# A stage between two graph layers: one pass over seven batches, or three phases over all of them, with the clear and one normalisation on ScalarE

## The diff under test

The Python loops now unroll all batches. The first phase divides, adds the input, takes the moments, and, one batch behind, prepares the scale and the negated mean times scale; ScalarE applies both as a per-partition scale and bias, and VectorE multiplies by gamma and adds beta two batches behind. The second phase is Gelu on ScalarE, and the addition of the input and the second moments on VectorE. The third is the second square root, the second normalisation and the store. ScalarE clears a seventh of the accumulator after each Gelu but the last, and the last seventh after the second square roots. The rows come in three pieces (7, 14 and 28 tiles) instead of two (7 and 42), and gamma and beta are loaded behind the first piece. Everything works in place in `sums` and `x_all`.

```diff
--- before.py
+++ after.py
@@ -1649,30 +1649,42 @@
         sb, ps, sem = scope(nc, ctx)
         x_all = sb("x_all2", [P, NODE_TILES, D])
         sums = sb("sums2", [P, NODE_TILES, AROW])
-        y = tiles_of(sb("y2", [P, BN])[:])
-        act_out = tiles_of(sb("gelu2", [P, BN])[:])
         gamma, beta = sb("gamma2", [P, D]), sb("beta2", [P, D])
         best_all, score, small = sb("best_all", [P, 1]), sb("score2", [P, 1]), sb("small2", [P, 1])
-        den, inv = sb("den2", [P, BT]), sb("inv2", [P, BT])
-        norm_a, norm_b = Norm(sb, sem, "norm2a"), Norm(sb, sem, "norm2b")
+        den, inv = sb("den2", [P, NODE_TILES]), sb("inv2", [P, NODE_TILES])
+        stats = sb("stats2", [P, BT, 6])
+        moments = [sb(f"moments2{k}", [P, NODE_TILES, 2]) for k in range(2)]
+        std = [sb(f"std2{k}", [P, NODE_TILES]) for k in range(2)]
         deg = ps("deg2", [P, NODE_TILES])
         params, best_ok, score_ok, small_ok, small_link = (
             sem(n) for n in ("params", "best_ok", "score_ok", "small_ok", "small_link"))
-        deg_mm, link, in_gelu, gelu_ok, x2_ok, stored = (
-            sem(n) for n in ("deg_mm", "link", "in_gelu", "gelu_ok", "x2_ok", "stored"))
-        first_in, rest_in, cleared = sem("first_in"), sem("rest_in"), sem("cleared")
+        deg_mm, link, x2_ok, stored, cleared = (sem(n) for n in ("deg_mm", "link", "x2_ok", "stored", "cleared"))
+        var_ok, std_ok = [sem("var_a"), sem("var_b")], [sem("std_a"), sem("std_b")]
+        root_ok, normed, shifted, gelu_ok = (sem(n) for n in ("root_ok", "normed", "shifted", "gelu_ok"))
+        away = sb("away2", [P, NODE_TILES])
+        pieces = (slice(0, BT), slice(BT, 3 * BT), slice(3 * BT, NODE_TILES))
+        piece_of = (0, 1, 1, 2, 2, 2, 2)
+        piece_in = [sem(f"piece_in{k}") for k in range(len(pieces))]
         block = ctx.enter_context(nc.Block())
+
+        def rows_of(i):
+            return slice(BT * i, BT * i + BT)
 
         @block.sync
         def _(sp):
-            sp.dma_start(gamma[:], row_of(w["L1_gnn_ln_gamma"])).then_inc(params, 16)
-            sp.dma_start(beta[:], row_of(w["L1_gnn_ln_beta"])).then_inc(params, 16)
-            gather_tiles(sp, sh, sums, AROW, x_all, sh.x1, first_in, rest_in)
-
-            @each_batch(sp)
-            def _(i):
+            by_tile = sh.acc[0:WIN, :].rearrange("p (c q f) -> p c q f", q=4, f=AROW)
+            x1 = sh.x1.rearrange("(c p) f -> p c f", p=P)
+            for k, tiles in enumerate(pieces):
+                for q in range(4):
+                    sp.dma_start(sums[WIN * q:WIN * q + WIN, tiles, :],
+                                 by_tile[:, tiles, q, :]).then_inc(piece_in[k], 16)
+                sp.dma_start(x_all[:, tiles, :], x1[:, tiles, :]).then_inc(piece_in[k], 16)
+                if k == 0:
+                    sp.dma_start(gamma[:], row_of(w["L1_gnn_ln_gamma"])).then_inc(params, 16)
+                    sp.dma_start(beta[:], row_of(w["L1_gnn_ln_beta"])).then_inc(params, 16)
+            for i in range(BATCHES):
                 sp.wait_ge(x2_ok, i + 1)
-                sp.dma_start(batch_rows(sh.x2, i), x_all[:, bass.ds(i * BT, BT), :]).then_inc(stored, 16)
+                sp.dma_start(batch_rows(sh.x2, i), x_all[:, rows_of(i), :]).then_inc(stored, 16)
             sp.wait_ge(stored, 16 * BATCHES)
 
         @block.gpsimd
@@ -1680,12 +1692,6 @@
             pool.partition_all_reduce(best_all[:], sh.best[:], P, bass.bass_isa.ReduceOp.max
                                       ).then_inc(best_ok, 1)
 
-            pool.wait_ge(deg_mm, 1)
-            pool.wait_ge(first_in, GATHERED)
-            pool.wait_ge(rest_in, GATHERED)
-            pool.memset(sh.acc[:], 0.0).then_inc(cleared, 1)
-            pool.wait_ge(cleared, 1)
-
         @block.tensor
         def _(pe):
 
@@ -1696,15 +1702,44 @@
 
         @block.scalar
         def _(act):
+            def roots(k, i):
+                act.wait_ge(var_ok[k], i + 1)
+                act.activation(std[k][:, rows_of(i)], moments[k][:, rows_of(i), 1], ACT.Sqrt,
+                               bias=sh.eps[:, 0:1]).then_inc(std_ok[k], 1)
+
             act.wait_ge(score_ok, 1)
             act.activation(small[:], score[:], ACT.Exp, bias=sh.minus_shift[:, 0:1]).then_inc(small_ok, 1)
-
-            @each_batch(act)
-            def _(i):
-                norm_a.scalar(act, sh, i)
-                act.wait_ge(in_gelu, i + 1)
-                act.activation(act_out, y, ACT.Gelu).then_inc(gelu_ok, 1)
-                norm_b.scalar(act, sh, i)
+            def centre_and_scale(i):
+
+                act.wait_ge(root_ok, i + 1)
+                for c in range(BT * i, BT * i + BT):
+                    ins = act.activation(sums[:, c, 0:D], sums[:, c, 0:D], ACT.Identity,
+                                         bias=away[:, c:c + 1], scale=std[0][:, c:c + 1])
+                ins.then_inc(normed, 1)
+
+            def clear(k):
+
+                cols = slice(k * BW * AROW, (k + 1) * BW * AROW)
+                act.copy(sh.acc[:, cols], sh.zero[:, 0:1].to_broadcast([P, BW * AROW])).then_inc(cleared, 1)
+
+            roots(0, 0)
+            for i in range(1, BATCHES):
+                roots(0, i)
+                centre_and_scale(i - 1)
+            centre_and_scale(BATCHES - 1)
+            act.wait_ge(deg_mm, 1)
+            for landed in piece_in:
+                act.wait_ge(landed, GATHERED)
+            for i in range(BATCHES):
+                y = sums[:, rows_of(i), 0:D]
+                act.wait_ge(shifted, i + 1)
+                act.activation(y, y, ACT.Gelu).then_inc(gelu_ok, 1)
+                if i < BATCHES - 1:
+                    clear(i)
+            for i in range(BATCHES):
+                roots(1, i)
+            clear(BATCHES - 1)
+            act.wait_ge(cleared, BATCHES)
 
         @block.vector
         def _(v):
@@ -1715,30 +1750,80 @@
             v.wait_ge(small_ok, 1)
             once.then(v.tensor_scalar(small[:], small[:], 1e-6, None, op0=ALU.mult))
             v.wait_ge(deg_mm, 1)
-            once.then(v.tensor_copy(sh.weight_sum[:], deg[:]))
-            v.wait_ge(params, 32)
-
-            @each_batch(v)
-            def _(i):
-                chain = Chain(v, link, i, 6 + 2 * NORM_LINKS)
-                v.wait_ge(first_in if isinstance(i, int) else rest_in, GATHERED)
-                out, x_rows = sums[:, bass.ds(i * BT, BT), :], x_all[:, bass.ds(i * BT, BT), :]
-                chain.then(v.tensor_scalar(den[:], out[:, :, D], small[:, 0:1], None, op0=ALU.add))
-                chain.then(v.reciprocal(inv[:], den[:]))
+            v.tensor_copy(sh.weight_sum[:], deg[:])
+            chain = Chain(v, link)
+
+            def moments_of(k, i, y):
+
                 for j in range(BT):
-                    ins = v.scalar_tensor_tensor(out=y[:, j, :], in0=out[:, j, 0:D],
-                                                 scalar=inv[:, j:j + 1], in1=x_rows[:, j, :],
+                    ins = v.bn_stats(stats[:, j, :], y[:, j, :])
+                chain.then(ins)
+                for j in range(BT):
+                    ins = v.bn_aggr(moments[k][:, BT * i + j, :], stats[:, j, :])
+                chain.then(ins)
+                v.sem_inc(var_ok[k], 1)
+
+            def divide_and_add(i):
+
+                rows = rows_of(i)
+                v.wait_ge(piece_in[piece_of[i]], GATHERED)
+                chain.then(v.tensor_scalar(den[:, rows], sums[:, rows, D], small[:, 0:1], None, op0=ALU.add))
+                chain.then(v.reciprocal(inv[:, rows], den[:, rows]))
+                for c in range(BT * i, BT * i + BT):
+                    ins = v.scalar_tensor_tensor(out=sums[:, c, 0:D], in0=sums[:, c, 0:D],
+                                                 scalar=inv[:, c:c + 1], in1=x_all[:, c, :],
                                                  op0=ALU.mult, op1=ALU.add)
                 chain.then(ins)
-                norm_a.vector(v, chain, y, i)
+                moments_of(0, i, sums[:, rows, 0:D])
+
+            def invert_root(k, i):
+
+                v.wait_ge(std_ok[k], i + 1)
+                chain.then(v.reciprocal(std[k][:, rows_of(i)], std[k][:, rows_of(i)]))
+
+            def prepare(i):
+
+                rows = rows_of(i)
+                invert_root(0, i)
+                v.scalar_tensor_tensor(out=away[:, rows], in0=moments[0][:, rows, 0], scalar=-1.0,
+                                       in1=std[0][:, rows], op0=ALU.mult, op1=ALU.mult).then_inc(root_ok, 1)
+
+            def scale_and_shift(i):
+
+                y = sums[:, rows_of(i), 0:D]
+                v.wait_ge(normed, i + 1)
                 chain.then(v.tensor_tensor(y, y, bcast_mid(gamma[:], BT), ALU.mult))
-                chain.then(v.tensor_tensor(y, y, bcast_mid(beta[:], BT), ALU.add))
-                v.sem_inc(in_gelu, 1)
+                v.tensor_tensor(y, y, bcast_mid(beta[:], BT), ALU.add).then_inc(shifted, 1)
+
+            def add_input(i):
+
+                rows = rows_of(i)
```

(29 more changed lines are left out.)

## What the kernel has to compute

```python
x = _layernorm(x + _L1_gnn_ref(x, edge_index, ...), axis=-1)
# inside _L1_gnn_ref:
denom = jax.ops.segment_sum(attn, dst, num_segments=n) + 1e-06
weights = attn / denom[dst]
messages = h[src] * weights[:, None]
agg = jax.ops.segment_sum(messages, dst, num_segments=n)
out = _layernorm(agg + node_states, ln_gamma, ln_beta)
return jax.nn.gelu(out, approximate=False)
```

## The kernel as it stood

| what | value |
| --- | --- |
| median of 3 runs | 9037.5 us (9031.83 to 9040.36) |
| the profiled execution | 9052.77 us, span 9051.0 us |
| granted TensorE clock, mean | 0.603 |
| VectorE busy | 4723.2 us (52%) |
| ScalarE busy | 1864.0 us (21%) |
| GpSimd busy | 6285.3 us (69%) |
| TensorE busy | 5043.9 us (56%) |
| first batch of the stage on VectorE | starts at 4528.77 us of the span |
| next edge stage, first transfer | starts at 4680.37 us |

### Profiler output for the unedited kernel

One profiled execution on the slowest core, in us unless ns is written; L12 is line 12 of the kernel. 1 busy time (PEld: TensorE's weight loads), 2 busy tenths in 40 slices (PEclk: granted clock), 3 DMA queues, 4 the chain that ended last, 5 costly groups with the idle time before them and its releaser, 6 DMA issues. The chain is left out here.

```text
span 9051.0 us, 168502 instructions
## 1 busy us (share of the span) xinstructions
PE 5043.9 (56%) x27621; PEld 4091.4 (45%) x27622; DVE 4723.2 (52%) x17868; ACT 1864.0 (21%) x9731; POOL 6285.3 (69%) x6531
## 2 busy tenths in 40 slices
PE   4656556566755555565516666666664444444443
PEld 3545445455644444444416555565653222222222
DVE  5555555555455555555565555555544444444445
ACT  1222222222122222222124444444431000000000
POOL 2777777777177777777637777777765777777772
PEclk6555555555755555555558888888786555555555
DMA  4222222222122222222222222222222111111112
GB/s 123 63 63 63 62 63 62 63 63 59 54 64 64 64 64 64 64 64 64 59 67 67 67 67 67 67 67 67 67 74 63 53 53 53 53 53 53 53 53 76
DMA packets 417507, 575.69 MB, mean 64 GB/s; under 512 B 128223, under 2 KB 305057, under 8 KB 416677
## 3 DMA queue, kind: packets, MB, share of 16 engines
q0 software_dynamic: 208192, 443.77, 18.5%
q10 hardware_dynamic: 135531, 79.84, 2.9%
q1 hardware_dynamic: 73662, 50.94, 2.0%
HBM read 541.03 MB, written 33.08 MB: 63 GB/s over the span
## 5 line engine op out<-in xcount | busy, mean ns | idle before, releaser
L883 POOL DMA_INDIRECT rows<-table_rows,src_all x3224 | 3052.0, 947 | 994.1 <-issue 982.1
L883 POOL DMA_INDIRECT rows<-table,src_all x1612 | 1566.5, 972 | 574.2 <-issue 491.0
L883 POOL DMA_INDIRECT rows<-x,src_all x1612 | 1572.2, 975 | 491.1 <-issue 491.1
L915 DVE TENSOR_TENSOR acc<-acc,out 128x129 f32 (+2 forms) x6012 | 1686.8, 281 | 161.8 <-DVE acc L915 0.7
L2161 PE MATMUL out<-rows,S 128*32 x4008 | 919.6, 409 | 1107.9 <-SPq L902 1078.4
L2161 PEld LDWEIGHTS out<-rows,S 128*32 128x32 f32 x4008 | 564.4, 157 | 1463.1 <-issue 1338.9
L1868 PE MATMUL per_base<-S,still 128*128 128x128 f32 x4016 | 685.1, 324 | 763.5 <-issue 506.4
L1071 PE MATMUL out<-rows,S 128*128 x4008 | 1013.2, 431 | 112.4 <-DVE S L1101 69.0
L1548 PE MATMUL out<-rows,S 128*64 x4008 | 980.7, 425 | 166.2 <-DVE S L1591 112.8
L1868 PEld LDWEIGHTS per_base<-S,still 128*128 128x128 f32 x4016 | 601.4, 229 | 829.0 <-issue 686.8
L1071 PEld LDWEIGHTS out<-rows,S 128*128 128x128 f32 x4008 | 872.7, 321 | 156.1 <-issue 154.3
(11 more groups left out here) (314 smaller groups left out, 5724.4 us busy)
## 6 DMA issues: line engine op xcount, KB each, us to landing
rows<-table_rows,src_all POOLq DMA_INDIRECT x3224
types<-types_tiled ACTq DMA_DIRECT2D x506, 64.0 KB
l_rel_rows<-rel_tiled ACTq DMA_DIRECT2D x1010, 32.0 KB
rows<-table,src_all POOLq DMA_INDIRECT x1612
rows<-x,src_all POOLq DMA_INDIRECT x1612
x<-x_all SPq DMA_DIRECT2D x14, 448.0 KB, 2.7
table<-acc ACTq DMA_DIRECT2D x7, 476.0 KB, 3.2
table_rows<-table ACTq DMA_DIRECT2D x7, 476.0 KB, 3.2
```

What stands on the lines that cost most here:

```text
L883: pool.indirect_dma_start(out=rows[:, t % RING, :], out_offset=None, in_=table[:, :], in_offset=bass.IndirectOffsetOnAxis(ap=sh.src_all[:, ...
L915: ins = v.tensor_tensor(to, to, out[0:rows, m % 2, u, 0:width], ALU.add)
```

## On the chip

Change in run time: -0.5%.

The changed kernel takes 8986.98 us (median of 5 runs, 8983.86 to 8994.32), the kernel before 9037.5 us (median of 5, 9031.42 to 9043.74): 50.5 us less, a ratio of 0.995 with a 95% interval of 0.994 to 0.9961.

What follows compares the result with a forecast made beforehand. VectorE was taken to set the stage's time: 4528.8 + 92 + 5 + 6 + 2 = 4634 us for the last normalisation, 42 earlier; less 2 for stores, 40 saved, so 8998 us, range 8988 to 9011.

Steps and rivals of the forecast that it cites:

- That the stage's time is the kernel's time: Whole stage: nothing of the next stage overlaps it, so a microsecond saved here is one saved in the kernel.
- The clear on GpSimd: Second batch: VectorE's operation on 7 columns took 21.16 us during GpSimd's 21.17 us clear; without it those 21 us go.
- VectorE's work per batch: All seven batches: from 17.3 us, after removed work and waits, 13.1 us a batch remain, 92 in seven, against 121.
- The preparation of the negated mean: First normalisation: new VectorE work of about 0.2 us a batch.
- ScalarE's second phase: Second phase: Gelu and six clears of 3.8 us take ScalarE 29.5 us against VectorE's 24; 5 to 6 exposed.
- Landing: First phase: last piece of rows lands near 4552, VectorE has about 18 us of work of 23; 5 us idle.
- handovers: Between phases: table loads and handovers cost 2 us.
- stores: Third phase: stores come every 2.1 us, faster than one lands; the last may lag by 2 us.

## Afterwards

### Why the prediction fell short

**What made the kernel faster, outright.** The stage fell by 48.2 us. The largest single cause is that GpSimd's clear no longer holds up VectorE: the clear on ScalarE gave 16.8 us where it was the last part to be added (128.85 to 112.01 us), and 19.9 us as the only change to the kernel before (160.24 to 140.32). The second is that VectorE no longer waits for ScalarE's Gelu and square roots, 13.5 us in the trace before and nothing with the three phases alone. These 13.5 us are part of the 24.0 us (160.24 to 136.20) that the three phases gave together with what comes with them: unrolled batches, rows in three pieces, and no separate semaphore increments between VectorE's steps. The first normalisation on ScalarE, added to that, gave 7.4 us (to 128.85).

**That the stage's time is the kernel's time: right.** The forecast was that nothing of the next stage overlaps this one, so that each microsecond counts in full. The stage lost 48.2 us and the median of the whole 50.5; the interval of the ratio stands for 35 to 54 us.

**The clear on GpSimd: right that it costs its full 21 us, open on which instructions it holds.** The forecast put the largest single loss on an operation of VectorE on 7 columns that took 21.16 us beside GpSimd's clear of 21.17. With the clear put back on GpSimd alone the operation took 21.30 us and the stage was 16.8 us longer: 21.3 of holding less 4.5 that VectorE no longer waits for ScalarE. With GpSimd's clear moved beside the second phase, its 21.17 us held nothing at all, and that kernel had the shortest stage of all, 107.5 us; its 8981.64 us for the whole are too near 8986.98 to be told from it. VectorE's additions of two tensors (1.09 us), its moments (1.45 us) and their aggregation (0.58 us) ran at full speed beside the clear; the `tensor_scalar` on 7 columns, with one tensor input, was held to the clear's end in each of four traces (19.97 to 21.31 us). The Trainium skill's page "SBUF — State Buffer", section "Who interferes with whom", states that copies, casts and `tensor_scalar` can, when their operands meet certain conditions, enter a mode that uses the port pair shared with GpSimd, and that an instruction with two SBUF inputs contends with a GpSimd instruction that reads SBUF, not with one that only writes it. By that rule a clear, which only writes, spares the additions and can hold the `tensor_scalar`, and the traces agree with both.

**VectorE's work per batch: mis-sized, and this is the step that failed.** The forecast left 13.1 us a batch, 92 in seven; the trace has 99.2 us from the first instruction to the last, of which VectorE waited 12.2 (6.8 for rows, 4.5 for ScalarE in the second phase, 0.9 for ScalarE's last normalisations), so 87.0 us, 12.4 a batch. The forecast took off the waits for Gelu and the roots and the loop's gap of 0.6 us, but kept every small gap between dependent steps. At four places in a batch of the kernel before, a separate semaphore increment makes that gap 0.14 to 0.15 us instead of 0.04, and in the loop the wait between the reciprocal and its user took 0.17 us. These are 0.5 to 0.6 us a batch, about 4 of the 5 us between 92 and 87, and those 5 are the largest part of the 8.2 us between the 40 forecast and the 48.2 measured. The preparation of the negated mean, sized at 0.2 us a batch, took 0.08 us from its start to that of the next instruction in most batches, which is most of the rest.

The 24.0 us that came with the three phases can be added up from the traces' rows in the same way: 13.5 us of waits for ScalarE (7.5 for Gelu, 6.0 for roots), 3.9 by unrolling (measured by itself, in one trace), about 2.9 from the increments (4 x 7 x 0.105), 2.8 because the wait for the rows shrank from 6.2 to 3.4 us, and 1.2 because the clear held VectorE for 19.97 us and not 21.16. That is 24.3. Of these terms only the unrolling had a run of its own.

**ScalarE's second phase: right in kind, too dear in size.** The forecast scaled a Gelu of 896 columns (0.949 us) to a clear of 3,612 columns in proportion, 3.8 us. It measured 3.18. Two sizes show the fixed part: (3180 - 949) / (3612 - 896) = 0.82 ns a column, and about 0.21 us for the instruction. Six waits of 0.75 us, 4.5 in all, stand against the 5 to 6 forecast. That these are so near is partly luck: six clears were 3.7 us cheaper than forecast, and VectorE's own work in the phase, which they hide behind, came to 22.3 us and not 24 (4563.52 to 4590.36, less the 4.5). The page "ScalarE: Activation LUTs" of the Trainium skill, section "What ACT_TABLE_LOAD costs", gives an ACTIVATE with immediate scale and bias 186 ns and 0.833 ns a column. An estimate by that page is 3.20 us for the clear, and the trace agrees with 3.18.

**Landing, handovers, stores.** The wait for the rows was sized at 5 us and was 6.8, in two parts (4.4 and 2.4), since the middle piece was waited for as well. Table loads and handovers were sized at 2 us, and VectorE waited 0.9, for the last normalisations alone. ScalarE's table loads, 1.28 us each, fell from 14 to 2, but that saved nothing: in the kernel before ScalarE was idle for 2.2 to 3.2 us behind a load, until VectorE had its next input ready. The stores were to end 2 us later behind the last normalisation than before; in fact 4.16 us lie between it and the next stage's first transfer, against 4.47 before.

So the misses, as microseconds saved beyond the forecast: VectorE's steps 5.0, clears 1.5, handovers 1.1, stores 2.3, landing -1.8. That is 8.1 of the 8.2.

**What stays open.** How much the three pieces of rows are worth against two was not tried alone. Nor was the order of the phases without the other things that came with it. That the separate increment, and nothing else, makes the 0.1 us is read from gaps inside one kernel and was not isolated by a run.

### What to carry to other kernels

When a tiny operation shows a duration far beyond its size, look for what another engine runs over exactly that time; then ask not only who could take that work over, but beside which instructions it does no harm: here the stage lost 16.8 us with the clear moved to ScalarE, and 21.4 with it moved in time on GpSimd (128.85 to 107.49 us). When a chain alternates between two engines, try to run all batches through one step before the next one: here 13.5 us of waits for the other engine went away. Before counting it as a gain that an engine has less to do, see whether anything waited for that work: twelve fewer table loads of 1.28 us saved nothing. Parts of a change don't add: the normalisation on ScalarE was worth 7.4 us without ScalarE's clears and 5.2 with them. Beside ScalarE's clears it brings VectorE 8.8 us earlier into the second phase, but 3.6 of these are lost again there, where VectorE then waits for ScalarE.

### What the runs showed of the hardware that was not expected

- The record of the held instruction can begin before that of the holder: with the clear put back on GpSimd, VectorE's operation is recorded from 4537.40 us and the clear from 4537.51, and it is VectorE that waited; with the loops unrolled and nothing else changed it is 4546.10 and 4546.22. In the kernel before it is the other way round, 4551.54 and 4551.51. The Trainium skill's page "SBUF — State Buffer", section "Who interferes with whom", says that whoever issues first gets the shared pair. Whether a record begins when the ports are asked for, no run here shows.
- An activation with a per-partition scale and bias was dearer than a plain copy: seven of 128 columns took 2.80 us, 0.40 each, where four plain copies of 128 columns took 0.99 us in the next stage, 0.25 each. VectorE does the same seven tiles in 1.89 us. Moving the work made it slower by itself and still shortened the stage.
- The first instruction of GpSimd in the next stage comes 9.4 us after that stage's first transfer in the kernel before, 10.4 in the changed one, and 8.6 with the phases alone (4657.96 - 4649.40). It stands ahead of the first gather in each of them, and its cause stays open.
